# Finding each slot's token by one-hot matmuls instead of scattering its row, and loading expert weights during mLSTM

## The diff under test

The padded table and the 32 scatters are gone. The normalized rows go to DRAM in token order by plain stores. For each tile and position the token's number and weight are found by 32 matmuls: a one-hot of the position within a tile (128 x 128 for each of 32 groups of pairs) times a one-hot of the tile, multiplied by token number + 1 and by weight (128 x 78). The tile loop then gathers its rows by token number with an indirect DMA on GpSimd, three tiles ahead. The b2 term moves into the loop: one VectorE addition per tile, before the weighting, with b2 broadcast to all partitions. So x is stored to the output without it. The router's two rounds become one unrolled pipeline over the 8 batches, and its stage and the tile loop become one block. The 8 loads of w1 now run within mLSTM, each into position-bias rows of a batch that mLSTM has finished with, in pieces of 128 floats; three of the eight w2 loads run there too.

```diff
-        rows_dram = nc.dram_tensor("slot_rows", [NT * P, ROW], F32).ap()
+        z_dram = nc.dram_tensor("hidden_rows", [B * S + P, D], F32).ap()
...
-                sp.dma_start(rows_dram.rearrange("(n p) d -> p n d", p=P),
-                             cst[:, C_W - ROW:C_W].unsqueeze(1).to_broadcast([P, NT, ROW])).then_inc(filled, 16)
...
-        co = Carve(G, NBUF * D)
+        NEARLY = 3
+        co = Carve(G[:, NEARLY * I // P * D:NBUF * D], (NBUF - NEARLY * I // P) * D)
...
+        f_wt = sem("f_wt")
+        w1s = KHf[:, :, :, :, 0:P]
+        w2s = KH[:, 0:E * (I // P) * D].rearrange("p (e n d) -> p e n d", e=E, n=I // P)
+
+        def load_w1(sp, e):
+            for k in range(KC):
+                sp.dma_start(w1s[:, k, :, e], w1_d[e, k * P:(k + 1) * P].rearrange("p (c n) -> p c n", n=P)).then_inc(f_wt, 16)
+
+        def load_w2(sp, e):
+            sp.dma_start(w2s[:, e], w2_d[e].rearrange("(k p) n -> p k n", p=P)).then_inc(f_wt, 16)
...
@@ -1100,6 +1112,15 @@
                     run_max(u)
                     if u % 2 == 0 and u // 2 + 1 < B:
                         context(u // 2 + 1)
+                    if u in (2, 3):
+                        load_w2(sp, u - 2)
+                    elif u % 2 == 0:
+                        sp.wait_ge(add_r, u - 2)
+                        load_w1(sp, u // 2 - 2)
+                load_w2(sp, 2)
+                for e in range(NUNIT // 2 - 2, E):
+                    sp.wait_ge(add_r, 2 * e + 2)
+                    load_w1(sp, e)
                 sp.wait_ge(m_ld, 16 * 5)
...
-        cw = Carve(U, U_W)
-        w1s = cw(E, KC, I)
+        cw = Carve(U[:, KH_W:U_W], U_W - KH_W)
...
-        w2s = KH[:, 0:E * (I // P) * D].rearrange("p (e n d) -> p e n d", e=E, n=I // P)
...
-                sp.dma_start(b2s[0:E], b2_d).then_inc(f_ld, 16)
+                prime(sp, counters, counters)
                 sp.dma_start(b1s, b1_d.rearrange("e p n -> p e n")).then_inc(f_wt, 16)
                 sp.dma_start(lgs, lg_d.rearrange("e p n -> p e n")).then_inc(f_wt, 16)
                 sp.dma_start(lbs, lb_d.rearrange("e p n -> p e n")).then_inc(f_wt, 16)
-                for e in range(E):
-                    sp.dma_start(w1s[:, e], w1_d[e].rearrange("(k p) n -> p k n", p=P)).then_inc(f_wt, 16)
-                    sp.dma_start(w2s[:, e], w2_d[e].rearrange("(k p) n -> p k n", p=P)).then_inc(f_wt, 16)
-
-                sp.wait_ge(f_x, 1)
+                sp.dma_start(b2bc.rearrange("p e d -> p (e d)"), b2_d.rearrange("e d -> (e d)").partition_broadcast(P)) \
+                    .then_inc(f_wt, 16)
+                for e in range(NEARLY, E):
+                    load_w2(sp, e)
                 sp.dma_start(out_d[0:B * S].rearrange("(t p) d -> p t d", p=P), X[:, :, :]).then_inc(f_st, 16)
                 sp.dma_start(out_d[B * S:B * S + P], X[:, 0]).then_inc(f_st, 16)
+                sp.wait_ge(f_wt, 16 * (4 + 3 * E))
                 sp.wait_ge(f_st, 32)
-                sp.wait_ge(f_wt, 16 * (3 + 2 * E))
+                sp.wait_ge(scat, 16 * NT)
 
...
-
-                pool.wait_ge(f_sl, 1)
-                pool.wait_ge(f_cb, 1)
-                for u in range(FS):
-                    pool.wait_ge(zr_r[u], B // FS + 1)
-                for k in range(2 * T):
-                    pool.indirect_dma_start(out=rows_dram, out_offset=bass.IndirectOffsetOnAxis(ap=slots[:, k:k + 1], axis=0),
-                                            in_=ZR[:, k % T, :], in_offset=None).then_inc(f_sc, 16)
-                pool.wait_ge(f_sc, 16 * 2 * T)
+                pool.wait_ge(in_tile, 1)
+                nc.gpsimd.tensor_tensor(load[:, 0], load[:, 1], tok_id.unsqueeze(2).to_broadcast([P, 2 * T, NT]), ALU.mult) \
+                    .then_inc(ids_r, 1)
+
+                def fetch(u):
+                    pool.indirect_dma_start(out=z_in[u], out_offset=None, in_=z_dram,
+                                            in_offset=bass.IndirectOffsetOnAxis(ap=tokg[:, u:u + 1], axis=0)) \
+                        .then_inc(z_ld[u], 16)
+
+                pool.wait_ge(z_st, 16 * (B + 1))
+                pool.wait_ge(tok_r, 1)
+                fetch(0)
+                fetch(1)
+                pool.wait_ge(tokg_r, 3)
+                fetch(0)
+                pool.wait_ge(f_st, 32)
+
+                def step(n, u, i):
+                    if live(n + 3):
+                        pool.wait_ge(tokg_r, n + 4)
+                        nc.gpsimd.tensor_tensor(pool_pad[:, 4 + u:5 + u], ones[:, 0:1], ones[:, 1:2], ALU.mult)
+                        fetch(1 - u)
+
+                    pool.wait_ge(y_r, done(n))
+                    nc.gpsimd.tensor_tensor(pool_pad[:, 2 * u:2 * u + 1], ones[:, 0:1], ones[:, 1:2], ALU.mult)
+                    pool.indirect_dma_start(out=out_d, out_offset=bass.IndirectOffsetOnAxis(ap=tok[:, u:u + 1], axis=0),
+                                            in_=ysb[u], in_offset=None, bounds_check=B * S + P - 1, oob_is_err=True,
+                                            compute_op=ALU.add).then_inc(scat, 16)
+
+                    pool.wait_ge(scat, 16 * (n + 1))
+                    nc.gpsimd.tensor_tensor(pool_pad[:, 2 * u + 1:2 * u + 2], ones[:, 0:1], ones[:, 1:2], ALU.mult) \
+                        .then_inc(put, 1)
+
...
+                for b in range(B + 1):
+                    if b < B:
+                        turn_hidden(b)
+                    if b >= 1:
+                        logits(b - 1)
 
...
-                pe.wait_ge(f_cb, 1)
-                pe.wait_ge(f_ld, 16)
-                for t in range(T):
-                    mm = pe.transpose(bank(4 + t // 4, 4, P)[0:E, t % 4], comb[:, t, :], ident)
-                mm.then_inc(f_ct, 1)
-                pe.wait_ge(f_cc, 1)
-                pe.wait_ge(f_sl, 1)
-                for t in range(T):
-                    mm = pe.matmul(bank(t // 2, 2, D)[:, t % 2], combT[0:E, t * P:(t + 1) * P], b2s[0:E],
-                                   start=True, stop=True)
-                mm.then_inc(f_bb, 1)
+                pe.wait_ge(ids_r, 1)
+                pe.wait_ge(wts_r, 1)
+                for k in range(2 * T):
+                    if k % NPOS == 0:
+                        pe.wait_ge(pos_r, k // NPOS + 1)
+                    mm = pe.matmul(bank(2, 2, NT), posh[:, k, :], load[:, :, k, :], start=(k == 0), stop=(k == 2 * T - 1))
+                mm.then_inc(filled_full, 1)
...
+                def store(b):
+                    act.wait_ge(hid_r, b + 1)
+                    act.dma_start(z_dram[b * S:(b + 1) * S].rearrange("(c p) d -> p c d", p=P), hid[b]).then_inc(z_st, 16)
...
+                for b in range(B + 3):
+                    if b < B:
+                        inv_std(b)
+                    if b >= 3:
+                        store(b - 3)
+                        copy_turned(b - 3)
+                act.dma_start(z_dram[B * S:B * S + P], hid[0][:, 0]).then_inc(z_st, 16)
                 act.wait_ge(f_df, 1)
                 nc.scalar.activation(M2, M2, ACT.Exp).then_inc(f_ex, 1)
-                act.wait_ge(f_ct, 1)
-                for k in range(4):
-                    ins = nc.scalar.activation(combT[0:E, k * 512:(k + 1) * 512], bank(4 + k, 512)[0:E], ACT.Copy)
...
-
-                for u in range(FS):
-                    dve.wait_ge(FL_cp[u], B // FS + 1)
-                link = Chain(dve, f_ch, FCHAIN * (B // FS))
+                link = Chain(dve, f_ch)
+                for b in range(1, B + 6):
+                    if b < B:
+                        moments(b)
+                    if b <= B:
+                        mean_var(b - 1)
+                    if b == 3:
+                        dve.wait_ge(f_rb, 1)
+                        link(nc.vector.tensor_tensor(rbb, bank(7, E), rbb, ALU.add))
+                    if 2 <= b < B + 2:
+                        hidden_rows(b - 2)
+                    if b >= 6:
+                        add_bias(b - 6)
+
+                dve.wait_ge(lg_cp, B)
                 iota = cst[:, C_IOTA:C_IOTA + E].unsqueeze(1).to_broadcast([P, T, E])
...
-                nc.vector.tensor_copy(slots[:, :], slot_f).then_inc(f_sl, 1)
+
+                link(nc.vector.tensor_copy(slots[:, :], slot_f))
+                link(nc.vector.tensor_scalar(slots[:, :], slots[:, :], P - 1, None, ALU.bitwise_and))
+                link(nc.vector.tensor_copy(pos, slots[:, :]))
+                link(nc.vector.tensor_tensor(first_of, slot_f, pos, ALU.subtract))
+                nc.vector.tensor_tensor(load[:, 1], first_slot.unsqueeze(1).to_broadcast([P, 2 * T, NT]),
+                                        first_of.unsqueeze(2).to_broadcast([P, 2 * T, NT]), ALU.is_equal).then_inc(in_tile, 1)
...
-                link(nc.vector.tensor_tensor(M2, M2, PR, ALU.mult))
-                link(nc.vector.tensor_tensor(OH[0], OH[0], wide(PR), ALU.mult))
-                link(nc.vector.tensor_tensor(OH[1], OH[1], wide(M2), ALU.mult))
```

(246 more changed lines are left out.)

131 lines of the change are left out of this document (22 added, 109 removed).

## What the kernel has to compute

```python
    logits = einsum('bld,ed->ble', _layernorm(x, rn_g, rn_b), router_w) + router_b
    top_w, top_idx = jax.lax.top_k(logits, 2)
    top_w = softmax(top_w)
    combine = einsum('blke,blk->ble', one_hot(top_idx, E), top_w)
    out = 0
    for e in range(E):                       # E = 8, D = 256, I = 1024
        h = _layernorm(x, ln_g[e], ln_b[e])
        h = gelu(h @ w1[e] + b1[e])
        h = h @ w2[e] + b2[e]
        out = out + combine[..., e:e + 1] * h
    x = x + out
```

## Baseline

| what | value |
|---|---|
| time, median of 3 (lowest to highest) | 932.97 us (929.94 to 933.18) |
| the profiled execution: its time / its span | 931.76 us / 929.8 us |
| busy: TensorE, VectorE, ScalarE, GpSimd | 81%, 42%, 38%, 47% of the span |
| fill of the slot table at the start | 5167.5 KB, 24.2 us from issue to landing |
| w1 and w2, 8 loads of 1024 KB each | 14.0 and 12.6 us from issue to landing |
| row gathers by GpSimd (position bias) | 239, 981 ns of GpSimd each, landing 2.8 us after issue |
| scatters of rows to slots | 32, 984 ns of GpSimd each |
| scatter-adds to the output in the tile loop | 39, 1880 ns of GpSimd each, landing 4.1 us after issue |
| idle time of GpSimd between the small instruction on line 1623 and the scatter-add behind it, in the loop | 0.53 us |
| VectorE in 480 to 500 us, inside mLSTM | 19.69 us of 20 busy; DMA share 0.60 |
| TensorE in 720 to 880 us, inside the tile loop | busy throughout, granted clock 1.00 |
| granted TensorE clock in 570 to 630 us | 0.50 |

### Profiler output for the unedited kernel

How to read it: one execution, slowest core, us unless ns; L and a number is a source line. 1 busy time by engine, 2 the same in 40 slices (tenths; PEclk the granted TensorE clock), 3 DMA queues, 4 the chain that set the end, 5 groups by cost and what they waited for, 6 DMA issues and landing times. The chain is left out here.

```text
span 929.8 us, 17472 instructions
## 1 busy us (share of the span) xinstructions
PE 756.8 (81%) x5868; PEld 688.5 (74%) x5869; DVE 393.3 (42%) x885; ACT 355.3 (38%) x886; POOL 433.7 (47%) x469
## 2 busy tenths in 40 slices
PE   4888888764999998775987734708999999999994
PEld 3677776653999998664877634508999999999993
DVE  2456656535454433221799755122233222323220
ACT  1333333215553443211777432103444444444430
POOL 5556656422777777772566310660333323333222
PEclk9999999976999999787899855558999999999997
DMA  8233333308435433335655169651222222222221
GB/s 267 64 97 99 112 93 101 86 29 220 138 97 151 138 101 101 106 104 130 200 159 156 27 200 377 236 195 36 34 34 39 38 38 34 34 40 38 37 30 17
DMA packets 74277, 98.44 MB, mean 106 GB/s; under 512 B 17801, under 2 KB 62801, under 8 KB 74225
## 3 DMA queue, kind: packets, MB, share of 16 engines
q1 hardware_dynamic: 53376, 53.28, 19.6%
q0 software_dynamic: 19488, 43.16, 18.8%
q10 hardware_dynamic: 1360, 1.31, 0.4%
HBM read 78.81 MB, written 18.91 MB: 105 GB/s over the span
## 5 line engine op out<-in xcount | busy, mean ns | idle before, releaser
L278 POOL DMA_INDIRECT G<-in_rpe,hopi x239 | 234.4, 981 | 130.3 <-issue 46.9
L1703 ACT ACTIVATE G<-ps,U 128x128 f32<-128x128 f32 x312 | 84.9, 384 | 185.9 <-PE ps L1652 185.9
L1652 PEld LDWEIGHTS ps<-G,QT 128*128 128x128 f32 x1248 | 147.6, 194 | 1.9
L1652 PE MATMUL ps<-G,QT 128*128 128x128 f32 x1248 | 147.7, 277 | 0.0
L1661 PE MATMUL ps<-G 128*128 x624 | 141.2, 379 | 0.9 <-DVE G L1750 0.9
L1661 PEld LDWEIGHTS ps<-G 128*128 128x128 f32 x624 | 115.5, 190 | 15.4 <-issue 1.3
L938 PE MATMUL ps<-U,PET 128*128 128x128 f32 (+3 forms) x768 | 103.4, 280 | 1.2 <-DVE U L1015 1.2
L910 PE MATMUL ps<-cst,G 128*128 128x128 f32 x478 | 77.3, 286 | 28.1 <-DMA G<-in_rpe,hopi 17.5
L938 PEld LDWEIGHTS ps<-U,PET 128*128 128x128 f32 x768 | 97.1, 199 | 1.5 <-ACT PET L968 1.4
L814 DVE COPY PET<-ps 128x512 f32<-128x512 f32 x64 | 44.0, 691 | 121.4 <-PE ps L910 121.4
L1624 POOL DMA_INDIRECT out<-G,slots x39 | 73.3, 1880 | 20.9 <-issue 20.9
(11 more groups left out here) (221 smaller groups left out, 1194.4 us busy)
## 6 DMA issues: line engine op xcount, KB each, us to landing
G<-run_max SPq DMA_DIRECT2D x16, 768.0 KB, 5.6
U<-in_w SPq DMA_DIRECT2D x8, 1024.0 KB, 14.0
G<-in_w SPq DMA_DIRECT2D x8, 1024.0 KB, 12.6
slot_rows<-cst SPq DMA_DIRECT2D x1, 5167.5 KB, 24.2
G<-slot_rows SPq DMA_DIRECT2D x39, 128.0 KB, 2.1
G<-in_rpe,hopi POOLq DMA_INDIRECT x239, 2.8
U<-in_ctx SPq DMA_DIRECT2D x8, 256.0 KB, 2.9
out<-X SPq DMA_DIRECT2D x1, 2048.0 KB, 9.1
```

Of the source, the lines that this page charges most:

```text
L278: pool.indirect_dma_start(out=dst, out_offset=None, in_=rpe_d, in_offset=bass.IndirectOffsetOnAxis(ap=hopi[:, n:n + 1], axis=0)) \
L1652: mm = pe.matmul(bank(1 + 2 * u + c // 4, 4, P)[:, c % 4], w1c[u][:, k, c * P:(c + 1) * P], hT[u][:, k, :], start=(k == 0), stop=(k == KC ...
L1703: ins = nc.scalar.activation(gel[u][:, c, :], bank(1 + 2 * u + c // 4, 4, P)[:, c % 4], ACT.Gelu, bias=b1c[u][:, c:c + 1])
```

## Timing with the edit

Run time went down by 1.6%.

The changed kernel takes 913.91 us (median of 10 runs, 909.88 to 918.34) against 930.07 us for the kernel before (925.38 to 933.18): a ratio of 0.9835, 95% interval 0.9805 to 0.9864. The profiled execution took 913.61 us, its span is 911.8 us.

The account below looks back on a forecast made before the run. The prediction took the kernel to be bound, where the change acts, by a 92.3 us serial stretch opening the expert stage. 932.97 us less 31 (stretch 30, fill 1) plus 6 (mLSTM 3, loop 3) gave 908 us; range 895 to 923.

Parts of the forecast that it names:

- The new stretch: Start of the expert stage, first instruction to first up matmul: 62 us instead of 92.3, so 30 us gone.
- logits: Pipelined router in the expert stage, no longer stopping between two halves: about 24 us instead of 31.
- slots: Expert stage, the step after the router's logits: 10 us.
- the operands of the search: Expert stage after the slots: lookup indices, the slot mask and its product on POOL, 7 us.
- its 32 matmuls: Expert stage, the search matmuls, twice the 16 logit matmuls of 6.83 us: 14 us.
- token numbers, gathers and scaling: End of the serial stretch: token numbers, two gathers of 981 ns, landing in 2.8 us, transpose and scale, 7 us.
- Half clock in the logits: Router in the expert stage: logits held up by half clock, 6.83 us for 16 matmuls.
- The price of loading 11 MB within mLSTM: mLSTM: weights share the queue where POOL's mask already waits 24.1 us for the run maxima; 3 us allowed.
- The loop: Tile loop: TensorE stays the limit at 7.24 us per tile, GpSimd's round 7.0 us; 3 us allowed for 39 tiles.
- The rival, a tile loop limited by GpSimd: Tile loop: gather costs as much as the scatter, lengthening its landing, 31 us; with DMA-bound mLSTM 943 us; slower 0.03.
- The fill at the start: Kernel start: the 5.2 MB fill, off the path but sharing the DMA with first loads; 1 us gained without it.

## Review

### Why the forecast of a faster kernel was right, and its gain too large

**The main cause.** The kernel is faster because the serial stretch at the start of the expert stage, from its first instruction to the first up matmul, fell from 92.3 to 65.6 us. Of these 26.8 us, 20.8 lie between the slots and the up matmul (50.3 us before, 29.5 after): there 32 scatters, one every 1.27 us on GpSimd, with their landing and reload gave way to 13.9 us of matmuls, the building of their operands and two gathers. Another 4.8 us lie in the logits (31.0 to 26.2 us), where two rounds became one pipeline, and 1.1 us in the slots. The pipeline was not run by itself, so this split is read from two traces and not tested. With the whole change except its early loads (all weights loaded in the expert stage) the kernel takes 0.9772 of the time before, 905.62 us. With the early loads alone it takes 1.0086, 935.90 us. The loads' place within mLSTM therefore takes back part of the gain; the whole change stands at 0.9835.

**The new stretch was put at 62 us and took 65.6** (65.5 to 66.2 in the four other kernels that keep the search and some early loads). The terms, forecast and measured: logits 24 and 26.2 us, slots 10 and 9.8, the operands of the search 7 and 8.6, its 32 matmuls 14 and 14.0 (at a granted clock of 0.50, which is 1.2 GHz; TensorE had worked 1.2 of the 18 us before), token numbers, gathers and scaling 7 and 6.9. The order of events was as said; the logits stayed TensorE's, a batch every 2.45 us at half clock, so the pipeline could not run at VectorE's pace. In the operands of the search, 1.8 us went to one small VectorE instruction that took 1.98 us beside a GpSimd product; the forecast did not have it. Half clock in the logits, which the forecast took as given, was not certain: with the early loads alone in the kernel before, half of the logits ran at a granted clock of 0.92 and took 3.9 us instead of 6.8.

**The price of loading 11 MB within mLSTM was put at 3 us; this is the term that was mis-sized.** mLSTM went from 108.9 to 116.0 us. In the changed kernel without the early loads it took 107.4 us, so by that comparison they cost 8.6 us; put into the kernel before they cost 4.7 us (113.6). Each is one trace, and the price is some 5 to 9 us. The forecast had seen the wait that they lengthen, GpSimd's masks for the run maxima (24.1 us before, 38.4 after), and gave no working for its 3 us. While VectorE was busy 19.7 of 20 us that wait held up little; with the loads the delay was larger than the margin: run maxima landed a median of 7.4 us after issue instead of 5.6, at worst 11.6 instead of 9.5. VectorE's wait for ScalarE, which follows the masks, rose from 8.6 to 19.9 us, and VectorE fell to 15.9 of 20 us. Eight loads of w1 alone cost 5.2 us and three of w2 alone 4.3, so it is no single load. With the loads on ScalarE's queue 4.9 of the 8.6 us were gone. That points to two parts, the place of the run maxima behind the weights in one queue and the shared DMA (at a share of 0.82 to 1.03 in that run), but one trace does not show how much each has. With the loads behind the last run maximum mLSTM's own work, to VectorE's last instruction, took 103.3 us, as without them (104.3): loads that came behind the run maxima did not slow it.

**What the early loads bring is 2.2 us.** The forecast did not ask this. With all loads in the expert stage the weights were there before the first gathered rows; only the first gather took 5.2 us to its transpose instead of 3.0, beside the last loads and the store of x. Moving either w1 or the three w2 was enough for the 2.2 us.

**The loop was put at +3 us and cost 2.4.** That is one trace: from the first up matmul to the end, six kernels with the new loop take 298.3 to 300.5 us and two with the old one 297.6 and 298.0. The rival, a tile loop limited by GpSimd, was wrong: the gather is 1.02 us of GpSimd, not the 1.7 us of a scatter-add, and 0.7 us of slack per tile is left under TensorE's 7.25. The forecast left 0.2 us: it put the gather with what belongs to it at 1.9 us, where its figures (0.19, 0.53 and 0.98 us) add up to 1.7, and the scatter-add itself now took 1.73 us instead of 1.88.

**The fill at the start was put at 1 us, and nothing shows it.** mLSTM started 0.9 us earlier, but the five other kernels without the fill start it anywhere from 428.8 to 432.2 us, and the two with it at 430.6 and 432.8. That this term came out is luck.

**Sum.** Forecast: -30 - 1 + 3 + 3 = -25 us. Profiled spans: -26.8 - 0.9 + 7.2 + 2.4 = -18.0 us; medians: -16.2 us. The stretch and mLSTM missed in the same direction. The gain of 1.65% is also under 2%: where faster means at least 2%, the outcome is one to which the forecast gave a chance of 0.03, and its 0.94 for faster was too sure: it forecast a gain of 2.7%, and its range went down to 1.1%.

### What to carry to other kernels

A load moved ahead of time into a stage whose DMA is partly idle was not free here, because the stage waits for other transfers through the same queue and the same DMA engines: look for the wait that ends on a DMA, and compare its slack with the new transfer, not with the share of idle time. Ask first whether the load was late where it stood; here it was not, and without the move the kernel took 0.9772 of the time before instead of 0.9835 (the intervals just overlap). Rows that are scattered one indirect DMA after another can be found by one-hot matmuls instead, if TensorE is idle there; here that paid even at half clock.

### What the runs showed of the hardware

Loads in pieces of 512 bytes did not reach the rate of loads with longer rows. The windows view of the kernel with all early loads behind the last run maximum, when w1's pieces were alone on the DMA (length, then busy time of PE, PEld, DVE, ACT, POOL, each with its instructions; granted clock, DMA share, GB/s), and below it that of the changed kernel when w2 was loaded and rows were stored:

```profile
532.00:540.00 8.00, 0.00 (x0) 0.00 (x0) 2.10 (x6) 1.27 (x4) 2.52 (x2) 0.50 1.13 286
540.00:546.00 6.00, 0.00 (x0) 0.00 (x0) 0.00 (x0) 0.00 (x0) 0.00 (x0) 0.50 1.20 290
```

```profile
560.00:570.00 10.00, 10.00 (x50) 10.00 (x50) 1.34 (x6) 2.39 (x4) 0.00 (x0) 0.50 1.09 385
```

With the DMA engines full in both (a share above 1), it is 286 to 290 GB/s against 385. The Trainium skill ("DMA: Bandwidth & Descriptors", Specifications) gives 512 bytes as the least transfer for the line rate; here pieces of just that size moved at three quarters of the rate of the longer rows.

SyncE could not run ahead with such loads: 16 of them, 8 MB, took it 33 us to issue, a median of 1.7 us for 512 KB, and the end of the stage waited.

A VectorE instruction of 16 elements per partition took 1.98 us beside a GpSimd product in the search (timeline of the change); the same form took 0.17 us in the kernel before, where GpSimd was idle:

```profile
584.22 2.28 POOL L1441 TENSOR_TENSOR G<-G,cst 128x1248 f32<-128x1248 f32 x1 [38.84 <-DVE G L1713]
...
584.55 1.98 DVE L1718 TENSOR_TENSOR PET<-PET 128x16 f32<-128x16 f32 x1
```

It ends when GpSimd does (586.53 and 586.50). The Trainium skill ("SBUF — State Buffer", Who interferes with whom) says that a VectorE instruction with two inputs in SBUF has to wait for a GpSimd instruction that reads SBUF, when that one came first; the trace agrees.
